# Attention values of both graphs of a pair issued together in TensorE's order, at the second graph's place

## The diff under test

In two places of TensorE's order the values of the first graph move down to stand directly before those of the second, and so do their waits; in layer 2 the wait for the second graph's ET also goes ahead of both. The instructions, their operands and the order of all other engines stay.

```diff
@@ layer 0
                     t.first_and_last("scores0", 1)
                     scores(2, 0)
-                if t.has(0):
-
-                    t.wait_ge(et_sb[0][0], t.now(0))
-                    t.wait_ge(v0_sb, t.now(0))
-                    t.wait_ge(t1_all, t.now(1))
-                    t.first_and_last(1, 3)
-                    values(0, 0, 1)
                 if t.has(1):
                     ... (A1 turned, then X0 turned)
                 if t.has(0):
 
+                    t.wait_ge(et_sb[0][0], t.now(0))
+                    t.wait_ge(v0_sb, t.now(0))
+                    t.wait_ge(t1_all, t.now(1))
                     t.wait_ge(et_sb[0][1], t.now(0))
+                    t.first_and_last(1, 3)
+                    values(0, 0, 1)
                     values(0, 1, 1)
@@ layer 2
                 if t.has(2):
 
-                    t.wait_ge(et_sb[2][0], t.now(2))
-                    t.wait_ge(k_lo[0], t.now(-1))
-                    t.first_and_last(0, 4)
-                    values(2, 0, 0)
-
                     t.wait_ge(prob[2][1], t.now(2))
                     t.first_and_last("scores1", 2)
                     turn_probs(2, 1)
...
                     mm.then_inc(o3_ps, 1)
                 if t.has(2):
 
+                    t.wait_ge(et_sb[2][0], t.now(2))
                     t.wait_ge(et_sb[2][1], t.now(2))
+                    t.wait_ge(k_lo[0], t.now(-1))
+                    t.first_and_last(0, 4)
+                    values(2, 0, 0)
                     values(2, 1, 0)
```

## The program it belongs to

```python
# layer 0 (b graphs, n = 128 nodes, H = 8 heads, DK = 32)
logits = jnp.einsum('bhqd,bhkd->bhqk', q, k) / np.sqrt(DK)
attn = jax.nn.softmax(logits + jnp.log(jnp.clip(adj, 1e-8, None))[:, None], axis=-1)
out = jnp.einsum('bhqk,bhkd->bhqd', attn, v)          # the "values" of layer 0
x = layer_norm(x + out @ Wo.T + bo)
...
# layer 2
attn = softmax(Q K^T / sqrt(32) + a_i + c_j + b_g + log(adjacency + 1e-9))
out = jnp.einsum('bhij,bjhd->bihd', attn, V)          # the "values" of layer 2
x = out + x
```

## Where the time went without the edit

| | |
|---|---|
| time, median of 3 runs | 2342.62 us (2340.49 to 2343.13) |
| profiled execution | span 2340.9 us |
| TensorE matmuls (PE) busy | 2143.2 us, 92% |
| TensorE weight loads (PEld) busy | 1884.7 us, 81% |
| VectorE (DVE) busy | 2091.3 us, 89% |
| ScalarE (ACT) busy | 1707.3 us, 73% |
| GpSimd (POOL) busy | 1109.5 us, 47% |
| granted TensorE clock | 0.9 in most of the 40 slices |

### Its profile

The page is one execution under the profiler, slowest core; times in us unless marked ns, Lnnn a source line. Parts: engine busy times, 40 slices in busy tenths (PEclk is TensorE's granted clock), DMA queues, the critical chain, the costliest instruction groups (busy, mean ns, idle before and its releaser), DMA issues. The chain is left out here.

```text
span 2340.9 us, 61318 instructions
## 1 busy us (share of the span) xinstructions
PE 2143.2 (92%) x18497; PEld 1884.7 (81%) x18497; DVE 2091.3 (89%) x8532; ACT 1707.3 (73%) x6165; POOL 1109.5 (47%) x914
## 2 busy tenths in 40 slices
PE   4699999999999999999999999999999999999986
PEld 3588888888888888888888888888888888888874
DVE  2599999999999999999999999999999999999973
ACT  2477777778778778777777877877877777777762
POOL 1344544544544554454454454454445445445431
PEclk8899999999999999999999999999999999999987
DMA  3122122122212212212212221221221221222210
GB/s 90 25 46 56 38 58 49 44 52 49 54 42 49 58 38 50 57 38 58 50 41 56 49 49 48 49 58 38 49 58 38 54 54 38 58 49 46 51 28 23
DMA packets 195041, 113.50 MB, mean 48 GB/s; under 512 B 11686, under 2 KB 194748, under 8 KB 195004
## 3 DMA queue, kind: packets, MB, share of 16 engines
q1 hardware_dynamic: 193120, 110.67, 20.1%
q0 software_dynamic: 480, 1.05, 0.3%
q10 hardware_dynamic: 1404, 1.32, 0.2%
HBM read 29.11 MB, written 16.78 MB: 20 GB/s over the span
## 5 line engine op out<-in xcount | busy, mean ns | idle before, releaser
L1243 POOL TENSOR_TENSOR E<-E,RS 128x1024 f32<-128x1024 f32 x256 | 488.1, 1907 | 773.3 <-DVE RS L944 767.4
L752 ACT ACTIVATE E<-E,NM 128x128 f32<-128x128 f32 x2048 | 791.1, 392 | 10.0 <-DVE NM L935 10.0
L935 DVE CUSTOM_DVE_ANT_0 E<-score_ps,BIAS 128x128 f32<-128x128 f32 x2048 | 451.1, 284 | 33.4 <-PE score_ps L378 33.2
L752 ACT ACTIVATION_READ_ACCUMULATOR E<-E,NM 128x1 f32 x2048 | 392.6, 192 | 0.0
L378 PE MATMUL score_ps<-KD,QT_hi 128*128 128x512 f32 x1024 | 346.2, 419 | 14.8 <-issue 7.1
L461 PE MATMUL score_ps<-ident,E 128*128 128x128 f32 x2048 | 275.8, 279 | 17.2 <-POOL E L1243 17.1
L469 PE MATMUL work<-ET,V 128*32 128x128 f32 x4096 | 166.4, 280 | 99.0 <-DVE KT L949 81.3
L461 PEld LDWEIGHTS score_ps<-ident,E 128*128 128x128 f32 x2048 | 229.1, 143 | 32.4 <-POOL E L1243 19.4
L469 PEld LDWEIGHTS work<-ET,V 128*32 128x32 f32 x4096 | 98.8, 109 | 170.3 <-issue 126.2
L378 PEld LDWEIGHTS score_ps<-KD,QT_hi 128*128 128x128 f32 x1024 | 174.6, 190 | 56.3 <-issue 25.5
L841 ACT ACTIVATE XT_hi<-work 128x512 fp32r<-128x512 f32 x64 | 38.2, 597 | 227.1 <-PE work L436 227.1
(11 more groups left out here) (199 smaller groups left out, 6949.3 us busy)
## 6 DMA issues: line engine op xcount, KB each, us to landing
KD<-KT SPq DMA_DIRECT2D x512, 128.0 KB, 2.8
X<-in_x SPq DMA_DIRECT2D x64, 256.0 KB, 2.8
out<-OUT SPq DMA_DIRECT2D x64, 256.0 KB, 2.6
adjs<-in_adj SPq DMA_DIRECT2D x64, 128.0 KB, 2.6
ET<-in_Wk ACTq DMA_DIRECT2D x2, 256.0 KB, 11.2
ET<-in_Wq SPq DMA_DIRECT2D x2, 256.0 KB, 13.6
ET<-in_Wv SPq DMA_DIRECT2D x2, 256.0 KB, 14.7
ET<-in_Wo ACTq DMA_DIRECT2D x1, 256.0 KB, 5.1
```

Of the source, the lines that this page charges most:

```text
L752: ins = nc.scalar.activation(E[l][:, g, h, :], E[l][:, g, h, :], ACT.Exp, scale=-1.0, bias=NM[l][:, j:j + 1], accum_out=SUM[l][:, j:j + 1])
L935: ins = nc.vector.tensor_tensor_reduce(out=E[l][:, g, h, :], in0=score_ps[:, g * C + m, r * P:(r + 1) * P], in1=bias[:, g * P:(g + 1) * P] ...
L1243: nc.gpsimd.tensor_tensor(E[l][:, g], E[l][:, g], RS[l][:, g * H:(g + 1) * H].unsqueeze(2).to_broadcast([P, H, P]), ALU.mult).then_inc(pro ...
```

## Forecast, written ahead of the run

Neither TensorE nor VectorE alone was taken to bound a turn; the end passes between them. +0.57 - 0.16 = +0.41 us a turn, over some 62 turns +25 us, about 2366 us; predicted 2365 us, range 2346 to 2382.

## On the chip

Slower: a run takes 1.0% more time than it did.

The change made the kernel slower by 1%: 2365.16 us (median of 4 runs, 2360.78 to 2366.46) against 2341.55 us, ratio 1.0104 with a 95% interval of 1.0089 to 1.0118. The granted TensorE clock is the same (0.984, before 0.983).

The account below looks back on a forecast made before the run.

Parts of the forecast that it names:

- layer 2's place: Second graph's ET copy and both values end about 0.9 us sooner, but TensorE's gain becomes idle time ahead of X3's transposes.
- the loss in layer 0's place: First graph's values, moved behind A1's transposes, leave 0.57 us idle; all behind starts later: +0.57 us a turn.
- VectorE's gain: In layer 2's place, layer 3's product comes sooner, removing VectorE's wait for it: -0.16 us a turn.
- The sum: Per turn, +0.57 - 0.16 = +0.41 us; over some 62 turns +25 us, about 2366 us.
- The other side: VectorE's work ahead of X3 doesn't hold TensorE; 0.9 us outweighs 0.57: -0.33 us a turn, about 2322 us; faster 0.13.

## Looking back

### Why the prediction was right, and which of its terms were not

**The cause of the 1%.** In layer 0's place TensorE has to wait for A1, layer 1's probabilities, which VectorE finishes at its own time. The first graph's 16 products used to run in that wait. Moved behind the transposes of A1 and X0, they leave it empty: TensorE stands 0.52 us ahead of the turning of A1, and the products push back layer 2's second scores, from 1.379 to 1.814 us behind that turning (means over some 50 turns). VectorE stood waiting for those scores already (0.34 us before, 0.33 us after) and now also waits 0.34 us for ScalarE's copy of the same late products (22.6 us in the whole trace, 0.3 us before), so every later step of the turn moved with them. The run that put only layer 0's values together took 2364.23 us against 2339.39 us, as much as the whole change (2365.16 against 2341.55). The run that left all values together and only turned X0 ahead of A1, so that four transposes filled the wait, took 2336.02 us: the cause is the empty wait, not the run of 32 products. The Trainium skill's page "PSUM — Partial Sum Buffer", section "Engine vs sequencer instructions", says that matmuls start in program order even where weight loads overlap them; the traces agree: the first graph's products, whose ET was ready (the scores ahead of them wait for the same ET), did not start in those 0.52 us, since the turning of A1 stands ahead of them.

**Right: layer 2's place brings nothing.** The prediction said that TensorE's values there end about 0.9 us sooner and that this is lost in a longer wait for X3 (layer 3's input, which VectorE writes), since VectorE's queue holds X3. Layer 2's values together, alone, took 2338.18 us against 2339.39 us, ratio 0.9992 (0.9982 to 1.0001). With two of VectorE's instructions ahead of X3 left out (layer 1's row sums), the same move saved 27.2 us (2299.71 to 2272.51). So TensorE's gain is real and worthless only while VectorE is behind. Its size was too low: counted from VectorE's copy of CT, the turning of layer 2's values came 1.3 us sooner (8.52 instead of 9.84 us), which was harmless since none of it counted. And the idle time went to two waits, 0.81 us ahead of scores that by the source wait for the keys' transfers, and 0.53 us ahead of the turning of X3.

**Size off: the loss in layer 0's place.** Forecast +0.57 us a turn, measured +0.435. The term was the time of 16 products, from their start to that of the next instruction (1200.79 to 1201.36 us). But the cost to put them next to 16 others is less: 32 in one run take 1.01 us (1213.16 to 1214.17), not twice 0.57 us. Within a run four products start every 0.109 us, so 16 more add 0.44 us; ahead of a run and behind it TensorE's weight loads stand idle for 0.17 and 0.20 us, in both kernels, and the joint run has these gaps once. That is where 0.13 us stayed. (The 0.21 us that the prediction took for a wait ahead of A1 are of the weight loads as well; ahead of the matmul no idle time stood. That A1 set the time there is shown otherwise: in every kernel it is turned 5.06 us after AC.)

**Wrong: VectorE's gain.** Forecast -0.16 us a turn, from a shorter wait for layer 3's product, passed on to X3. The wait did go: the instruction that it stood ahead of (OUT) starts 0.68 us after the end of VectorE's aggregation of layer 1's statistics instead of 0.92 us (means over some 50 turns). But X3 starts 4.58 us after that end, before 4.57 us, so none of the 0.24 us got through. The normalization of layer 1 stands between. It starts sooner and ends no sooner: it took 1.42 us instead of 1.18 us beside GpSimd's addition of beta, and in all seven traces it ended 0.47 to 0.48 us after that addition, from starts 0.33 to 0.59 us behind the addition's start. GpSimd's addition itself begins 1.12 us after the end of VectorE's aggregation, so the gain couldn't get past it. The Trainium skill's page "SBUF — State Buffer", section "SBUF: two separate sides", calls the port pair of VectorE and GpSimd an exclusive lock, "not a bandwidth split"; the common ends agree with it, though no run here took the addition away to show it alone. What VectorE did gain up to X3, 0.04 us a turn, lies further ahead: its KT starts that much sooner after the copy of CT.

**The sum was right partly by luck.** Forecast +0.57 - 0.16 = +0.41 us a turn; measured +0.435 in layer 0's place, -0.284 up to OUT and +0.246 from there to X3, which is +0.397 us. The loss was put 0.13 us too high and the net gain of VectorE 0.12 us too high, and the two errors cancel. The last step of the sum adds to the luck: over 62 turns 0.41 us is 25 us, which added to the median of 2342.62 us gives 2368 us, not 2366. The time, 2365.16 us against a forecast of 2365 us, doesn't show this; the segments do.

**The other side.** The prediction's way to a faster kernel, about 2322 us, needed VectorE's queue ahead of X3 not to be what holds TensorE. The runs exclude it: taking the two row sums out of that queue alone saved 1.7% (2299.71 against 2338.83 us). But that queue may not be VectorE's work alone: the second row sum took 1.49 us beside GpSimd's multiplication by gamma, the first, which began before it, 0.41 us, and in the five kernels that have it the second ended 0.28 us after that multiplication. No run separates VectorE's work there from its waiting beside GpSimd.

### What to carry to other kernels

In an engine's fixed order, look at what an instruction stands in front of, not only at what it waits for: ready work just ahead of a late operand was free here, and cost 0.435 us of its 0.57 us a turn when it was moved behind it. Before closing a long idle time (here 1.22 us), follow the engine to its next handover; if another engine is already behind there, the idle time only moves. When a reorder is wanted all the same, put something else that is ready into the gap, as turning X0 first did here. And before an engine's gain is passed on along its queue, look for an instruction of another engine beside it that sets when its next one ends.

### What the runs showed of the hardware

- Joining two runs of 16 small products (32 columns of weights, 128 columns moving) shortened them from 2 x 0.57 us to 1.01 us; within a run four started every 0.109 us.
- VectorE's normalization from SBUF to SBUF beside a GpSimd addition took 1.16 to 1.18 us or 1.42 to 1.44 us, and in all seven traces ended 0.47 to 0.48 us after the addition: its duration told of its start, not of its work.
- A row sum of two SBUF operands on VectorE (128x256) took 0.41 us as the first of a pair and 1.49 to 1.51 us as the second, which began 0.18 to 0.19 us behind a GpSimd multiplication of 1.40 us; the second ended 0.28 to 0.29 us after that multiplication in all five kernels that have it. The multiplication itself took 1.40 us there and 1.28 to 1.29 us in the two kernels without row sums.
